# Who issues the transfers of the split maxima: SP's queue or ScalarE

**Profile.** The page is one execution under the profiler, slowest core; times in us unless marked ns, Lnnn a source line. Parts: engine busy times, 40 slices in busy tenths (PEclk is TensorE's granted clock), DMA queues, the critical chain, the costliest instruction groups (busy, mean ns, idle before and its releaser), DMA issues.

```text
span 480.6 us, 9285 instructions
## 1 busy us (share of the span) xinstructions
PE 381.6 (79%) x3206; PEld 178.7 (37%) x3206; DVE 363.9 (76%) x939; ACT 267.2 (56%) x620; POOL 171.5 (36%) x298
## 2 busy tenths in 40 slices
PE   3335459889888899888987779987999989989865
PEld 2222033334333334333432233444445445445431
DVE  7214719899989997899988872267999999999951
ACT  2301126787768785778766756454555555545432
POOL 6823304342334332333210001113555555555433
PEclk9999999999989997899989999799999999999965
DMA  3389850775446753477535302202233233223200
GB/s 113 112 164 194 163 157 1 164 147 122 119 109 163 164 131 83 118 165 150 116 82 111 71 4 51 50 1 52 51 94 93 62 90 94 63 70 100 79 14 32
DMA packets 61792, 47.06 MB, mean 98 GB/s; under 512 B 19784, under 2 KB 57114, under 8 KB 61746
## 3 DMA queue, kind: packets, MB, share of 16 engines
q1 hardware_dynamic: 61746, 46.47, 41.3%
HBM read 27.84 MB, written 17.92 MB: 95 GB/s over the span
## 4 chain that ended last, share of the span: by engine, by line
PE 38%; DVE 27%; ACT 9%; DMA 9%; issue 7%; POOL 5%; SPq 4%; POOLq 0%; DVEq 0%; ACTq 0%
PE psum L633 10%; DVE neg_max_f L1168 8%; PE psum L592 8%; DMA stacks<-aug_pairs 5%; ACT probs L860 3%; PE psum L618 3%; POOL qk_rest L491 3%; ACT qk_levels L830 3%; DVE kv_one L1235 3%; PE psum L650 2%; DVE kv_sel L1229 2%; DVE neg_max L1068 2%; PE psum L573 2%; DVE kf_rows L1140 2%; DMA wgate_rows<-in_L_ffn_W_gate 2%
## 5 line engine op out<-in xcount | busy, mean ns | idle before, releaser
L1068 DVE TENSOR_REDUCE neg_max<-psum 128x2 f32<-128x512 f32 x256 | 166.4, 684 | 53.7 <-PE psum L592 52.8
L860 ACT ACTIVATE probs<-psum 128x512 f32<-128x512 f32 x256 | 144.6, 595 | 44.7 <-PE psum L618 42.1
L592 PE MATMUL psum<-stacks 54*128 54x256 bf16 x512 | 97.2, 295 | 33.3 <-DMA stacks<-aug_pairs 22.6
L618 PE MATMUL psum<-stacks 57*128 57x256 bf16 x512 | 95.2, 284 | 0.7
L633 PE MATMUL psum<-probs,v_cols 128*32 128x256 f32 x1024 | 85.4, 407 | 6.5 <-ACT pv_out L830 6.5
L592 PEld LDWEIGHTS psum<-stacks 54*128 54x128 bf16 x512 | 33.0, 97 | 101.2 <-DVE neg_max L1068 48.4
L1168 DVE TENSOR_REDUCE neg_max_f<-psum 128x4 f32<-128x512 f32 x64 | 43.6, 688 | 11.5 <-PE psum L764 11.5
L487 POOL TENSOR_TENSOR qk_f<-qk_raw,mask_all 128x512 f32<-128x512 f32 x16 | 20.3, 1269 | 85.1 <-ACT qk_raw L830 82.4
L521 POOL TENSOR_SCALAR_AFFINE_SELECT probs_f<-probs_f 128x512 f32<-128x512 f32 x64 | 40.8, 649 | 23.2 <-ACT probs_f L926 20.4
L926 ACT ACTIVATE probs_f<-psum 128x512 f32<-128x512 f32 x64 | 36.3, 595 | 6.3 <-PE psum L779 5.2
L830 ACT ACTIVATE qk_raw<-psum,bias_col 128x256 f32<-128x256 f32 x32 | 14.7, 470 | 37.9 <-PE psum L574 37.9
(11 more groups left out here) (130 smaller groups left out, 607.6 us busy)
## 6 DMA issues: line engine op xcount, KB each, us to landing
stacks<-pairs SPq DMA_DIRECT2D x32, 384.0 KB
pairs<-qk_levels SPq DMA_DIRECT2D x32, 192.0 KB, 4.6
pairs<-qk_levels SPq DMA_DIRECT2D x32, 128.0 KB, 4.6
qf_levels<-qf_lev SPq DMA_DIRECT2D x32, 96.0 KB, 1.9
qf_stack<-qf_levels SPq DMA_DIRECT2D x16, 192.0 KB, 2.9
ctx<-in_ctx SPq DMA_DIRECT2D x16, 128.0 KB, 4.4
mask_all<-in_mask_Bx1x_fk SPq DMA_DIRECT2D x16, 128.0 KB, 4.3
pairs<-qk_levels SPq DMA_DIRECT2D x32, 64.0 KB, 4.7
```

Of the source, the lines that this page charges most:

```text
L592: last = mm(psum[:, bank_max[b.times(H, h) % len(bank_max)], t * C:(t + 1) * C], stacks[first:first + MAX_X, b.slot(RING), 0, h // 2, t * ...
L618: last = mm(psum[:, bank_exp[h % 2], t * C:(t + 1) * C], stacks[first:first + ROWS_X, b.slot(RING), 1, h // 2, t * P:(t + 1) * P], stacks[ ...
L860: nc.scalar.activation(probs[:, quad % 2, j, :], psum[:, bank_exp[e % 2], :], ACT.Exp)\
L1068: v.tensor_reduce(out=neg_max[:, nxt.slot(), h % 2, h // 2 * PT:(h // 2 + 1) * PT], in_=psum[:, bank_max[nxt.times(H, h) % len(bank_max)], ...
```

**Old kernel.**

| what | value |
|---|---|
| time, median of 3 runs | 481.2 us (480.04 to 482.92) |
| profiled execution, own time | 482.32 us |
| profiled execution, span | 480.6 us |
| TensorE busy | 381.6 us (79%) |
| VectorE busy | 363.9 us (76%) |
| ScalarE busy | 267.2 us (56%) |
| GpSimd busy | 171.5 us (36%) |
| step 107.73 to 122.44 us: VectorE, TensorE, ScalarE busy | 13.72, 12.96, 11.59 of 14.71 us |

**Computes.**

```python
q = jnp.einsum('oc,bct->bot', Wq, target) + bq[None, :, None]
k = jnp.einsum('oc,bcs->bos', Wk, source) + bk[None, :, None]
v = jnp.einsum('oc,bcs->bos', Wv, source) + bv[None, :, None]
...
dot = jnp.einsum('bhdt,bhds->bhts', q, k) / math.sqrt(HEAD_DIM)
mask = target_mask[:, :, :, None] * source_mask[:, :, None, :]
dot = mask * dot - (1.0 - mask) * NEG
amap = jax.nn.softmax(dot, axis=-1) * mask
out = jnp.einsum('bhts,bhds->bhdt', amap, v)
...
x = x + jnp.tanh(g_xattn[0]) * _L0_xattn_ref(_layernorm(x, axis=-1), ctx_2048, ...)
x = x + jnp.tanh(g_ffn[0]) * _L0_ffn_ref(_layernorm(x, axis=-1), ...)
```

**Patch.** SP no longer issues the transfers of the maxima. ScalarE issues the two of them itself, right behind its copy, after a wait for that copy's end. With the wait for the copy gone from SP's queue, nothing there holds the stack of a batch back until its slot is free, so SP now waits for the second scores of the batch that had the slot before; and the stack's semaphores are one per slot of the ring rather than two.

```diff
-        stack_in = [sem(f"stack_in{i}") for i in range(2)]
+        stack_in = [sem(f"stack_in{i}") for i in range(RING)]
...
+                reached(sp, S["scores_exp"], b, H, H - RING * H)
                 sp.wait_ge(levels_out[b.slot()], b.uses(LEVEL_DMAS * DMA, LEVEL_DMAS * DMA))
...
-            def load_max(b):
-                if not live(b):
-                    return
-                sp.wait_ge(S["maxT_copied"], b.times(1, 1))
-                for par in range(2):
-                    first = par * HALF + MAX_X
-                    sp.dma_start(stacks[first:first + LEVELS, b.slot(RING), 0],
-                                 max_rows[par * MAX_COLS:(par + 1) * MAX_COLS, :])\
-                        .then_inc(max_in[b.slot()], DMA)
 
             def cross_step(s):
-                load_max(s)
                 if s.c < 0:
                     write_levels(s + 3)
                     load_stack(s + 3)
...
                     copy(max_rows[:, :], psum[0:LEVELS * H * PT, BANK_C, 0:P // 2].bitcast(BF16))\
                         .then_inc(S["maxT_copied"], 1)
+
+                    act.wait_ge(S["maxT_copied"], b.times(1, 1))
+                    for par in range(2):
+                        first = par * HALF + MAX_X
+                        act.dma_start(stacks[first:first + LEVELS, b.slot(RING), 0],
+                                      max_rows[par * MAX_COLS:(par + 1) * MAX_COLS, :])\
+                            .then_inc(max_in[b.slot()], DMA)
```

More of the change, by code:

```diff
@@ L357, in load_stack @@
                                  pairs[b.index][:, :, :, par].rearrange("s n d h c -> (n d) s (h c)"))\
-                        .then_inc(stack_in[b.slot()], DMA)
+                        .then_inc(stack_in[b.slot(RING)], DMA)
                     first += NP * DX
@@ L585, in max_free @@
                 if h == 0:
-                    pe.wait_ge(stack_in[b.slot()], b.uses(STACK_DMAS * DMA, STACK_DMAS * DMA))
+                    pe.wait_ge(stack_in[b.slot(RING)], b.uses(STACK_DMAS * DMA, STACK_DMAS * DMA, RING))
                 reached(pe, S["max_taken"], b, H, h + 1 - len(bank_max))
```

**Estimate beforehand.** The prediction took cross attention steps of some 14.4 us, with VectorE, TensorE and ScalarE coupled by PSUM banks, as the bound. ScalarE's delay 15 us, less 6 us for early stacks and 3 us for gaps, gave 6 us slower: 487 us, range 476 to 494.

**Effect.** Slower: a run takes 7.2% more time than it did.

The changed kernel takes 516.09 us (median of 4 runs, 513.86 to 518.61) against 482.06 us for the kernel before beside it: a ratio of 1.0722, 95% interval 1.0649 to 1.0796. That is 34 us slower, far above the range. The profiled execution took 513.86 us, its span is 512.1 us. The ratios leave out a run more than 1.5% above the fastest of its kernel (488.08 us of the kernel before here), which the medians keep, so a ratio can differ a little from that of two medians.

What follows compares the result with a forecast made beforehand.

Steps and rivals of the forecast that it cites:

- the price of that stall: Cross attention: ScalarE's delay returns in the next step; twelve such steps cost 14 us, the last batch one more, 15 us.
- 3 us that gaps would absorb: Cross attention steps: gaps absorb some of ScalarE's added delay, so 3 us is taken off the 15 us.
- The issues take ScalarE what they took SP, 1.49 us: Behind ScalarE's copy of the maxima: the two transfer issues take ScalarE the same 1.49 us as SP.
- TensorE would stand 1.18 us a step: At TensorE's second scores two heads further on in that bank: it waits 1.18 us for the delayed exponential's end.
- The early stack gives back 6 us: Cross attention: earlier stack loads save 0.2 us a step and about 2 us in each of two last steps, 6 us.
- The way to the other side: Issuing costs ScalarE little of 1.49 us, most of 11.7 us stack waits comes back: 473 us; chance 0.2 for faster.

**Why the direction was right and the size was not.**

The prediction was 487 us, 6 us slower, and the kernel became 34 us slower. The main cause is that two transfer issues, 1.50 us, were put on ScalarE between its copy of the maxima and its next exponential, a place without any slack: TensorE then stands 1.7 us in a step, and in 8 of the 11 middle steps its clock falls to half at that stall. With the issues alone on ScalarE the kernel took 522.25 us; with them back on SP and the rest of the change kept, 478.2 us; with 1.66 us of other work in their place, 515.83 us; with the issues moved two heads later, 482.38 us. The direction was right for the reason given. The step that failed is the price of that stall: 15 us, less 3 us that gaps would absorb, was 12 us, and it measured 37.9 us (516.09 - 478.2).

- *The issues take ScalarE what they took SP, 1.49 us.* Right: 1.50 us. The delay of the next exponential, 1.59 us by the prediction, was 1.68 us.
- *TensorE would stand 1.18 us a step.* The place was right and the size was not: the step at full clock grew by 1.68 us. I set the end of the delayed exponential against the second scores of head 6 (112.51 us in the trace before). But TensorE waits for that exponential ahead of the first scores of that head, and the trace before already lists such waits for the exponential at the line of the first scores, 6.8 us in 16 of them. These scores began at 112.25 us, 0.15 us after the exponential had ended at 112.10; where TensorE plainly stood for it, in the changed kernel, it also went on 0.14 us after that end (171.11 and 171.25 us). The slack of 0.41 us that I took off was not there.
- *Gaps would absorb 3 us.* They absorbed nothing. A step of the middle went from 14.39 us, with the stack loaded early and SP issuing, to 16.06 us. A late step, in which ScalarE has no projections to copy and is busy 9.34 us in place of 11.26, went from 12.32 to 14.00 us: 1.7 us in both.
- *The early stack gives back 6 us.* The size came out, the parts only in some measure. With the stack loaded early and SP issuing the kernel gained 4.4 us by the medians (478.2 against 482.62 us), 6.7 us by the ratio (0.9862, 0.9812 to 0.9913). It is right that `pv_out` holds TensorE at the same place; that wait doubled, from 5.7 to 11.7 us, and the full-clock steps of the middle gained nothing where I had said 0.2 us. Two late steps gained 1.3 us each where I had said 2 us. That is 2.7 us; where the rest lies stays open, so that the sum was met is in part luck.
- *What was not in the sum: TensorE's clock.* Behind the stall the granted clock was 0.50, and the projection behind it took 1.15 us in place of 0.63 us. The eleven middle steps lost 26.7 us to the kernel before: 18.5 us are the hold of ScalarE (11 x 1.68), 8.3 us are steps below full clock. The trace before had four such steps of the eleven, with the fall at TensorE's waits for the stack and `pv_out`, and they could have been read as a warning that this engine is near the edge.
- *The way to the other side, an issue that costs ScalarE little and 473 us.* It did not happen where the issues were put; two heads later, where they ran beside an exponential and in an idle stretch, a middle step at full clock took 14.39 us, as with SP issuing.

The Trainium skill says in "DMA: Bandwidth & Descriptors", section "Issuing engines are not separate DMA queues", that issuing from several engines saves only the time of the sequencer that starts the transfers. The trace agrees, and adds the other side: taking the 1.49 us off SP's queue was worth nothing to a step of the middle (14.39 us with SP issuing and with ScalarE issuing two heads later), and the 1.50 us put on ScalarE's right behind the copy cost it 1.68 us.

The Trainium skill describes in "TensorE: Matmul & The Clock Gate", section "HAM oscillation — how this bites in real kernels", a loop in which a wait of some 3 to 5 us that comes back with every tile lets TensorE's clock fall each time, so that the next tile starts at the lower level. The trace agrees in kind for 8 of 11 steps, in which the clock fell at the stall that comes back with every step, and the work behind it ran at 0.50 in the one that is shown; the stall here is shorter, 1.7 us.

**What to carry to other kernels.**

A transfer issue on a computing engine holds what stands behind it in that engine's queue, and is to be priced like an instruction of its length in the place where it stands: look for the first instruction behind it, who waits for that, and whether that wait is already the last to end. If the issue first waits for the engine's own last result, it also empties the engine; put it some instructions later, where the result is long there, and it can cost little or nothing: here two heads later made 16.06 us of a full-clock step 14.39 us. Set the delayed instruction against the first instruction of the other engine that waits for it in program order, not the one that uses its buffer. When a change makes TensorE stand in every step, let the work behind the stall at half clock be one end of the range, and read from the trace before whether some steps already lose their clock, and where.

**What the runs showed that was not expected.**

The loss grows faster than the time for which ScalarE is held. With one issue on ScalarE and one on SP (TensorE stands 0.95 us) 9 of 11 middle steps kept full clock and the kernel took 10.7 us more than with both on SP; with both on ScalarE (1.7 us) 3 of 11 did, and it took 37.9 us more. The place tells the same: with one issue on ScalarE, and with both on SP and no other work in their place, every fall of the clock in the middle steps came 11 to 12 us behind the copy, at TensorE's wait for `pv_out`; with two, eight came at the new stall and one at the old place. But a stall does not settle it: three steps of the changed kernel, among them the one from 134.93 us, took 16.06 or 16.07 us at a granted clock of 1.00 throughout. What tells those steps from the others was not tried.

ScalarE's queue can issue a transfer while the engine computes: with the issues moved two heads later, the first began at 129.63 us and the exponential that stands ahead of it in the program ran from 129.70 to 130.29 us. In the changed kernel the issue waits for the end of the copy that the engine has just started, and began at 168.97 us, 0.04 us after that end (168.67 + 0.26).
